# Routed experts by token lists of max8 rounds, in pairs on two column tiles, with results added into DRAM tables

### Which function is being tuned?

```python
E, I, K, G, TG, SCALE, C = 32, 176, 6, 8, 3, 16.0, 48
logits = x @ gate_w.T                                   # T tokens x 32 experts
# keep the best 3 of 8 groups of experts, zero the rest
probs = jax.nn.softmax(scores, axis=-1)
topk_w, topk_idx = jax.lax.top_k(probs, K); topk_w = topk_w * SCALE
pos = jnp.take_along_axis(jnp.cumsum(oh, axis=0) - 1, flat_e[:, None], axis=1)[:, 0]
slot = jnp.where(pos < C, flat_e * C + pos, E * C)      # an expert takes its first 48 tokens
buf = jnp.zeros((E * C + 1, h), x.dtype).at[slot].set(x[tok_idx])
gu = jnp.einsum('ech,ehf->ecf', buf[:E * C].reshape(E, C, h), w_gate_up)
g, u = jnp.split(gu, 2, axis=-1)
yb = jnp.einsum('eci,eih->ech', jax.nn.silu(g) * u, w_down)
out = jnp.einsum('tk,tkh->th', topk_w, y_pairs)         # y_pairs: yb at each token's slots
gu_s = x @ ws_gate_up; gs, us = jnp.split(gu_s, 2, axis=-1)
out = out + jax.nn.silu(gs) * us @ ws_down              # the shared expert
```

### Which lines change?

The expert lists are no longer made by one-hot matmuls. The chosen mask is turned by four transposes, so that a partition holds one expert over 512 tokens; it is multiplied by keys that fall with the token's number, and six rounds of max8, with match_replace between them, give each partition its first 48 tokens. Four small matmuls bring the four partitions of an expert side by side, and the same search over 192 columns gives the list. Empty slots point at spare rows.

The normed rows and the routing weights lie together in a DRAM table of 288 columns, and GpSimd gathers 16 tiles of 128 rows, one per pair of experts (64 rows each). The pair's matmuls run on two column tiles of 64, with the slots as the stationary side; the activation is turned by two transposes. ScalarE weights the result as it leaves PSUM, and an indirect DMA adds the 128 rows into two DRAM tables, one for either expert of a pair; each waits for the one before. The shared expert's down matmuls lie between those of the pairs, and VectorE adds them to the rows. The tables are zeroed at the start by DMA; at the end both are read back and added, and ScalarE normalises. Weights stream through a ring of eight pairs, all of which is filled ahead of the experts.

The diff, cut to its core:

```diff
+LANE = 64
+PAIRS = E // 2
+WR = 8
+XD = D + E
+ACCR = N + P
+ROUNDS = C // 8
...
+    x1_d = nc.dram_tensor("x1_rows", (ACCR, XD), F32, kind="Internal").ap()
+    acc_d = nc.dram_tensor("acc_rows", (2 * ACCR, D), F32, kind="Internal").ap()
...
+            sp.wait_ge(zeros_set, 1)
+            zero = pacc[:, :, :].rearrange("p b t -> p (b t)")
+            rows = acc_d.rearrange("(p r) d -> p (r d)", p=P)
+            for c0 in range(0, 2 * ACCR // P * D, 2 * T):
+                cn = min(2 * T, 2 * ACCR // P * D - c0)
+                sp.dma_start(rows[:, c0:c0 + cn], zero[:, 0:cn]).then_inc(zeros_out, 16)
+            sp.dma_start(x1_d[N:ACCR, :], zero[:, 0:XD]).then_inc(zeros_out, 16)
...
+            def expert_weights(p):
+                sp.dma_start(wgu[:, p % WR], wgu_v[:, 2 * p:2 * p + 2]).then_inc(ew_in[p % WR], 16)
+                sp.dma_start(wd[:, p % WR], wd_v[:, 2 * p:2 * p + 2]).then_inc(ew_in[p % WR], 16)
+            for p in range(WR):
+                if p in (1, 3):
+                    b = p // 2
+                    sp.wait_ge(x1_done, b + 1)
+                    sp.dma_start(x1_v[:, TT * b:TT * b + TT, 0:D], yacc[:, TT * b:TT * b + TT, :]).then_inc(x1_out, 16)
+                expert_weights(p)
+            sp.wait_ge(wts_done, 1)
+            sp.dma_start(x1_v[:, :, D:XD], wts[:, :, :]).then_inc(wts_out, 16)
+            for p in range(WR, PAIRS):
+                sp.wait_ge(ey_done, p - WR + 1)
+                expert_weights(p)
+            sp.wait_ge(added, 16 * PAIRS)
+            sp.wait_ge(sd_done, NT)
+            for k in range(NT // 2):
+                sp.dma_start(accA[:, 2 * k:2 * k + 2, :], accA_v[:, 2 * k:2 * k + 2, :]).then_inc(acc_in[k], 16)
+                sp.dma_start(accB[:, 2 * k:2 * k + 2, :], accB_v[:, 2 * k:2 * k + 2, :]).then_inc(acc_in[k], 16)
...
+            for m in range(4):
+                last = nc.tensor.transpose(ps[:, 3, P * m:P * m + P], sel[:, 4 * m:4 * m + 4, :].rearrange("p i e -> p (i e)"), ident[:, :])
+            last.then_inc(selt_done, 1)
...
-            pe.wait_ge(info_in, 1)
-            for i in range(NT):
-                pe.wait_ge(onehot_done, i + 1)
-                for q in range(3):
-                    last = mm(ps[0:NI, q, :], info[:, i, :], onehot[:, i, 512 * q:512 * q + 512], start=i == 0, stop=i == NT - 1)
-            last.then_inc(infot_done, 1)
...
+            pe.wait_ge(firsts_done, 1)
+            for r in range(4):
+                last = mm(ps[0:E, 2, C * r:C * r + C], ident[:, E * r:E * r + E], firsts[:, :], start=True, stop=True)
+            last.then_inc(merge_done, 1)
+            for n in range(SHARED_SECOND, SHARED_THIRD):
+                shared_up(n)
+            pe.wait_ge(lists_done, 1)
+            for u in range(2):
+                last = mm(ps[:, 3, 0:PAIRS], lists[:, 1 - u:3 - u, :].rearrange("e k c -> e (k c)"), lane[:, u, :], start=u == 0, stop=u == 1)
             last.then_inc(slot_done, 1)
...
+            def gate_up(p):
+                pe.wait_ge(ew_in[p % WR], 32 * (p // WR) + 32)
+                pe.wait_ge(xbt_read, KC * (p // 4) + KC)
+                if p == 0:
+                    pe.wait_ge(gu_read, SHARED_UNITS)
+                if p >= 2:
+                    pe.wait_ge(eact_done, p - 1)
+                for c in range(KC):
+                    for u in range(2):
+                        last = mm(ps[LANE * u:LANE * u + LANE, 4 + p % 2, 0:2 * FI], xbT[:, c, P * p + LANE * u:P * p + LANE * u + LANE],
+                                  wgu[:, p % WR, u, c, :], start=c == 0, stop=c == KC - 1, tile_position=(0, LANE * u))
                 last.then_inc(egu_done, 1)
...
+            def turn_act(p):
+                pe.wait_ge(eact_done, p + 1)
+                if p == 0:
+                    pe.wait_ge(xbt_read, 2 * KC)
+                else:
+                    pe.wait_ge(et_read, p)
+                for f in range(2):
+                    last = nc.tensor.transpose(ps[0:FH, 0, P * f:P * f + P],
+                                               actE[:, p % 2, FH * f:FH * f + FH], ident[:, :])
+                last.then_inc(et_done, 1)
+            def expert_down(p):
+                pe.wait_ge(et_read, p + 1)
+                if p >= 2:
+                    pe.wait_ge(ey_evac, p - 1)
+                for f in range(2):
+                    for u in range(2):
+                        last = mm(ps[LANE * u:LANE * u + LANE, 6 + p % 2, 0:D], actT[:, p % 2, f, LANE * u:LANE * u + LANE],
+                                  wd[:, p % WR, u, f, :], start=f == 0, stop=f == 1, tile_position=(0, LANE * u))
                 last.then_inc(ey_done, 1)
...
-            def combine(i, m0, m1):
-                for m in range(m0, m1):
-                    mm(ps[:, i % 4, 0:D], ohT[:, i, m, :], y_hi[:, m, :], start=m == 0, stop=False)
-                    last = mm(ps[:, i % 4, 0:D], ohT[:, i, m, :], y_lo[:, m, :], start=False, stop=m == SC - 1)
-                if m1 == SC:
-                    last.then_inc(comb_done, 1)
...
+            for n in range(2 * KC):
+                slots_turned(n)
+            gate_up(0)
+            for p in range(PAIRS):
+                if p + 1 < PAIRS:
+                    gate_up(p + 1)
+                turn_act(p)
+                if p < NT:
+                    shared_down(p)
+                expert_down(p)
...
+            def expert_out(p):
+                act.wait_ge(ey_done, p + 1)
+                if p >= 4:
+                    act.wait_ge(added, 16 * (p - 3))
+                for u in range(2):
+                    rows = slice(LANE * u, LANE * u + LANE)
+                    ins = nc.scalar.activation(ye[rows, p % 4, :], ps[rows, 6 + p % 2, 0:D], ACT.Copy,
+                                               scale=xg[rows, p, D + 2 * p + u:D + 2 * p + u + 1])
+                ins.then_inc(ey_evac, 1)
...
+            for n in range(SHARED_UNITS):
                 shared_product(n)
-            pool.wait_ge(posb_done, 1)
-            for k in range(len(HELPED)):
-                apart(HELPED[k])
-                if SHARED_FIRST + k <= SHARED_SECOND:
-                    shared_product(SHARED_FIRST + k)
-            for n in range(SHARED_FIRST + len(HELPED), SHARED_SECOND + 1):
-                shared_product(n)
-            pool.wait_ge(tok_done, 1)
+            pool.wait_ge(place_done, 2)
             pool.wait_ge(x1_out, 16 * B)
-            def gather(m):
-                nc.gpsimd.indirect_dma_start(xg[:, m, :], None, x1_d, bass.IndirectOffsetOnAxis(ap=toki[:, m:m + 1], axis=0)).then_inc(xg_in[m // 4], 16)
-            def add_shared(i):
-                pool.wait_ge(sd_read, i + 1)
-                nc.gpsimd.tensor_tensor(yacc[:, i, :], yacc[:, i, :], sdown[:, i % 4, :], ALU.add).then_inc(sd_added, 1)
-            for m in range(SC):
-                gather(m)
-                if m >= 4:
-                    add_shared(m - 4)
-            for n in range(SHARED_SECOND + 1, SHARED_UNITS):
-                shared_product(n)
-            for i in range(SC - 4, NT):
-                add_shared(i)
-            for i in range(NT):
-                pool.wait_ge(var2, i + 1)
-                nc.gpsimd.tensor_tensor(lnr[:, i:i + 1], lnv[:, i:i + 1], mhalf[:, 0:1], ALU.pow).then_inc(rln2, 1)
+            pool.wait_ge(wts_out, 16)
+            for p in range(PAIRS):
+                nc.gpsimd.indirect_dma_start(xg[:, p, :], None, x1_d, bass.IndirectOffsetOnAxis(ap=toki[:, p:p + 1], axis=0)).then_inc(xg_in[p // 4], 16)
+            for p in range(PAIRS):
+                pool.wait_ge(ey_evac, p + 1)
+                if p:
+                    pool.wait_ge(added, 16 * p)
+                nc.gpsimd.indirect_dma_start(acc_d, bass.IndirectOffsetOnAxis(ap=acci[:, p:p + 1], axis=0), ye[:, p % 4, :], None,
+                                             compute_op=ALU.add).then_inc(added, 16)
+            for k in range(NT // 2):
+                pool.wait_ge(var2, k + 1)
+                nc.gpsimd.tensor_tensor(lnr[:, 2 * k:2 * k + 2], lnv[:, 2 * k:2 * k + 2], mhalf[:, 0:2], ALU.pow).then_inc(rln2, 1)
...
+            counted(v.tensor_tensor(key[0][:, :], ps[:, 3, :], order[:, :], ALU.mult))
...
+            def first_eight(dst, keys):
+                for r in range(ROUNDS):
+                    counted(v.max(dst[:, 8 * r:8 * r + 8], keys[r % 2]))
+                    settle()
+                    if r + 1 < ROUNDS:
+                        counted(v.match_replace(keys[1 - r % 2], dst[:, 8 * r:8 * r + 8], keys[r % 2], -1.0))
+                        settle()
+            first_eight(firsts[:, :], (key[0][:, :], key[1][:, :]))
+            dve.sem_inc(firsts_done, 1)
+            v.tensor_tensor(wts[:, :, :], wts[:, :, :], rrow[:, :].unsqueeze(2).to_broadcast([P, NT, E]), ALU.mult).then_inc(wts_done, 1)
+            dve.wait_ge(merge_done, 1)
+            counted(v.tensor_copy(merge[0][:, :], ps[0:E, 2, 0:4 * C]))
+            settle()
```

(253 more changed lines are left out.)

206 lines of the change are left out of this document (30 added, 176 removed).

### What does the profiler show before the change?

The page is one execution under the profiler, slowest core; times in us unless marked ns, Lnnn a source line. Parts: engine busy times, 40 slices in busy tenths (PEclk is TensorE's granted clock), DMA queues, the critical chain, the costliest instruction groups (busy, mean ns, idle before and its releaser), DMA issues.

```text
span 1211.0 us, 22025 instructions
## 1 busy us (share of the span) xinstructions
PE 1122.9 (93%) x7071; PEld 914.2 (75%) x7071; DVE 991.7 (82%) x1395; ACT 681.8 (56%) x1111; POOL 796.3 (66%) x719
## 2 busy tenths in 40 slices
PE   4799999999999999999999999999998695899998
PEld 3588888887888888888778787888886552487788
DVE  3499999998999999999999989999998869525554
ACT  2476667676767677666667676767676141022200
POOL 1488787877778888888787877788887527160011
PEclk9899999999999999999999999999999778799999
DMA  4110000000000111010100000000100520019801
GB/s 156 44 37 22 32 22 30 26 26 26 26 26 26 32 38 35 17 35 22 30 22 30 26 26 26 26 26 26 39 23 1 156 95 0 14 44 245 223 28 53
DMA packets 42142, 55.67 MB, mean 46 GB/s; under 512 B 8864, under 2 KB 34816, under 8 KB 42112
## 3 DMA queue, kind: packets, MB, share of 16 engines
q1 hardware_dynamic: 36336, 49.49, 13.6%
q10 hardware_dynamic: 5200, 4.22, 1.2%
q0 software_dynamic: 576, 1.57, 0.5%
HBM read 49.37 MB, written 4.33 MB: 44 GB/s over the span
## 4 chain that ended last, share of the span: by engine, by line
PE 48%; DVE 30%; issue 14%; ACT 4%; DMA 2%; POOL 1%; DVEq 1%; SPq 0%; ACTq 0%; POOLq 0%
PE ps L356 11%; PE ps L358 9%; PE ps L357 9%; DVE prob_lo L1038 6%; DVE yacc L1114 5%; PE ps L618 4%; DVE vS_lo L1038 3%; PE ps L626 3%; DVE qhat_hi L1048 2%; PE ps L384 2%; ACT prob_hi L675 2%; PE ps L390 2%; DVE qhat_lo L1038 2%; PE ps L643 2%; PE ps L644 2%
## 5 line engine op out<-in xcount | busy, mean ns | idle before, releaser
L1038 DVE TENSOR_TENSOR prob_lo<-praw,prob_hi 128x1024 fp32r<-128x1024 f32 (+7 forms) x256 | 370.3, 1475 | 7.3 <-ACT prob_hi L675 7.0
L894 POOL TENSOR_TENSOR pacc<-pacc,praw 128x768 f32<-128x768 f32 (+2 forms) x192 | 268.0, 1396 | 12.8 <-POOL praw L879 9.2
L675 ACT ACTIVATE prob_hi<-praw 128x1024 fp32r<-128x1024 f32 (+7 forms) x256 | 170.7, 681 | 148.5 <-POOL praw L879 144.5
L879 POOL TENSOR_SCALAR_AFFINE_SELECT praw<-praw 128x128 f32<-128x128 f32 x256 | 136.6, 544 | 159.0 <-ACT praw L714 159.0
L708 ACT ACTIVATE praw<-ps,rstd 128x1024 f32<-128x1024 f32 (+7 forms) x256 | 188.5, 737 | 84.9 <-PE ps L358 46.4
L714 ACT ACTIVATE praw<-praw 128x1024 f32<-128x1024 f32 (+7 forms) x256 | 165.5, 672 | 0.0
L356 PE MATMUL ps<-qhat_hi,kT_hi 128*128 128x512 f32 (+3 forms) x384 | 138.6, 361 | 16.8 <-DVE qhat_lo L1038 15.8
L356 PE MATMUL ps<-prob_hi,vS_hi 128*128 128x512 f32 (+3 forms) x384 | 136.5, 356 | 5.0 <-DVE prob_lo L1038 5.0
L358 PE MATMUL ps<-qhat_hi,kT_lo 128*128 128x512 f32 (+3 forms) x384 | 134.1, 349 | 0.0
L357 PE MATMUL ps<-prob_lo,vS_hi 128*128 128x512 f32 (+3 forms) x384 | 133.3, 347 | 0.0
L357 PE MATMUL ps<-qhat_lo,kT_hi 128*128 128x512 f32 (+3 forms) x384 | 133.3, 347 | 0.0
(11 more groups left out here) (168 smaller groups left out, 2405.2 us busy)
## 6 DMA issues: line engine op xcount, KB each, us to landing
rqB<-rq_rows SPq DMA_DIRECT2D x32, 512.0 KB, 3.8
wgu<-in_wgu SPq DMA_DIRECT2D x32, 352.0 KB
wd<-in_wd SPq DMA_DIRECT2D x32, 176.0 KB
wraw<-in_wqkv SPq DMA_DIRECT2D x16, 256.0 KB, 3.7
wv<-in_wqkv SPq DMA_DIRECT2D x16, 128.0 KB, 2.1
woraw<-in_wo SPq DMA_DIRECT2D x16, 128.0 KB, 2.1
yacc<-in_x SPq DMA_DIRECT2D x1, 2048.0 KB, 14.2
x_rows<-yacc SPq DMA_DIRECT2D x2, 1024.0 KB, 7.9
```

Source lines behind the costliest of these rows:

```text
L675: return nc.scalar.activation(dst, src, ACT.Copy)
L879: nc.gpsimd.affine_select(out=diag, in_=diag, compare_op=ALU.is_ge, fill=0.0, base=0, pattern=[[1, P]], channel_multiplier=-1).then_inc(ma ...
L894: nc.gpsimd.tensor_tensor(pacc[:, b, P * j:T], before, raw, ALU.add).then_inc(pacc_done, 1)
L1038: v.tensor_tensor(dst, x_, hi.bitcast(F32), ALU.subtract).then_inc(done, 1)
```

### How fast was the old version?

| | us |
|---|---|
| median of three timed executions | 1210.62 |
| lowest, highest | 1206.24, 1211.33 |
| the profiled execution, own time | 1212.71 |
| the profiled execution, span | 1211.0 |

### What was expected?

The prediction took the chain behind the attention loop as the bound: first gate-up 1040 us, experts 83 (to 1123), read-back and stores 31 (to 1154), late start 5, span 1159, time about 1160; range 1120 to 1202.

### What happened to the run time?

The edit saved 3.3% of the run time.

The kernel after takes 1168.84 us (median of four, 1168.05 to 1169.86) against 1210.97 us: an estimated ratio of 0.9666, 95% interval 0.9635 to 0.9697. The profiled execution took 1168.05 us with a span of 1166.3 us, 44.7 us less than before (1211.0).

The account below looks back on a forecast made before the run.

Parts of the forecast that it names:

- Lists: Between expert choice and first gate-up: new searches give lists at about 1011 us, not 1053, and gate-up at about 1040.
- Experts: Expert pairs with their scatter-adds, from the first gate-up: 5.2 us a pair, 83 us in all, ending at 1123.
- End: Closing read-back and store: 4.2 MB read, 2.1 MB stored, 27 us at 236 GB/s plus some 4 us, ending at 1154.
- Start: Kernel start: 4.6 MB of zeros take 19 us behind the first loads, so the query norms' broadcast lands about 5 us late.
- The strongest way to a slower time: Expert stage: sixteen scatter-adds at 10 us each take 160 us, ending near 1236; chance of slower overall 0.08.

### Why was the prediction near in its sum and wrong in three of its steps?

The main cause of the 42 us: the experts start 48.3 us earlier (first gate-up 1035.7 us instead of 1084.0), most of it because the slots are known 20.0 us after the choice of experts instead of 61.0, and their stage including the adding up is 22.3 us shorter, which the read-back and its closing loop give back in part (25.9 us). The 1160 us predicted were 9 us short of the 1168.84 measured, and that it was so near is in part luck: terms that were 16.6 us too small stand against others that were 9.3 us too large.

**Lists: the size was right, partly by luck, and the reason incomplete.** The forecast had the choice of experts at 993 us as before, the lists at 1011, the first gate-up at about 1040. The choice came at 985.2, the slot matmul ended at 1005.3 and the gate-up started at 1035.7. From the choice to the gate-up 50.4 us were needed, not 47: one step left out is that TensorE finishes a unit of the shared expert (3.70 us) before it turns the mask. The 7.1 us by which the choice came earlier were not foreseen; eight normalisations ahead of it, 8.31 us beside GpSimd's setup in the kernel before, took 3.96 beside the smaller setup of the kernel after. The 14 us from the first gather to the gate-up came out (13.9), but for eight gathers landed and not four.

The search costs what the rows of single operations said: six max8 at 0.69 us and five replacements at 0.68, then the same over 192 columns at half of that. But the forecast took the 61 us of the old lists as the price of the old method. A good part was VectorE standing still beside GpSimd: one multiply took 20.2 us in the kernel before and 0.69 in the kernel after. With the old method kept, GpSimd's one-hot tiles given to VectorE and its setup delayed, the kernel took 1192.67 us, 16.5 us less than the kernel before. In the profiled executions that starts the experts 21.4 us earlier without any new lists; the other 27 of the 48 us are what the new lists give beyond it: 20.0 us from the choice to the slots where the old method still takes 49.3, some 5 us of them beside GpSimd's products. The Trainium skill (SBUF — State Buffer, Who interferes with whom) says that a VectorE instruction with two SBUF inputs and a GpSimd instruction that reads SBUF exclude each other. The trace agrees: the multiply reads two SBUF tensors and stood still beside GpSimd's reading operations, and the max8 rounds, with one SBUF input, kept 0.69 us beside the same GpSimd products.

**Experts: this step failed.** The forecast gave 5.2 us a pair from the first gate-up on, 83 us in all; measured are 97.0. TensorE was faster than the 5.2: where it sets the pace, the four matmuls of 352 columns took 1.19 us where one after another would be 2.4, so the column tiles run side by side, and a whole pair takes 3.85 us (the forecast had named 3.5 for this case and not used it). The chain of dependent adds into the DRAM tables set the pace instead: sixteen in 85.5 us, 5.3 on average, close to the 5.2 assumed. What was left out is the way from the first gate-up to the first add, 11.6 us, in which no add is under way: 4.4 us for the gate-ups of the first two pairs, at a mean granted clock of 0.57, and 3.5 us in which ScalarE and VectorE wait for what the profile calls another core or an unknown queue, in all four kernels with the new experts alike; the cause of this wait stays open. Two runs show that the chain is the limit: with two adds in flight, the odd pairs into tables that are neither zeroed nor read back, the kernel took 1146.35 us, 22.5 less, and without the weight loads beside the adds (half of the experts then have wrong weights) 1154.62 us, 14.2 less. An undisturbed add costs about 4.45 us from issue to issue (0.69 to issue, some 3.75 to land); beside the weight stream it was up to 9.5. The Trainium skill (DMA: Bandwidth & Descriptors, Queues, rings and completion order) says that each DMA engine takes turns between its queues, whole packets at a time; the slower landings of the adds, 8.75 us beside the weights, agree with it. No run here shows the packets' order.

**End: right in size, wrong in mechanism.** The forecast took 31 us from 6.3 MB read back and stored at 236 GB/s and 4 us behind them; measured are 33.6, and that the size fits is luck. The 236 GB/s were no ceiling: the row that they come from has the DMA engines busy 0.72 of the time, and the kernel before itself moved 300 GB/s from 954 to 979 us. The tables came in at up to 375 GB/s and were there some 17 us before the end. Of the 33.6 us only the first 3.5 are a wait for the read-back; the loop through VectorE and GpSimd, eight rounds mostly of 3.28 us, takes 26.2 (1136.2 to 1162.4), and the last tiles and their store 3.9. With the power on GpSimd hidden by another order, rounds took 2.73 us and the end 31.1; that kernel took 1165.52 us, too small a step to be told apart by times alone.

**Start: this step failed, with little weight.** The zeros were to delay the broadcast of the query norms by 5 us. The chain has that broadcast at 33.16 us, against 33.83 before: the DMA engines moved 320 GB/s over the first 29 us, not 236, and the last zeros landed at 29.0, before the broadcast came.

The terms add up: 14.0 us too little for the experts and 2.6 us for the end, 4.3 us too much up to the gate-up (1040 against 1035.7) and 5 us for a delay that did not come: 14.0 + 2.6 - 4.3 - 5 gives 7.3, the difference of the spans (1159 and 1166.3).

The strongest way to a slower time, adds of 10 us each, came near in two adds of sixteen (9.5 and 8.7 us from issue to issue) and only while weights flowed.

### What carries over to other kernels?

Before an old stage is replaced, look at its longest single instruction: here one of 20 us for work of 0.7 was a collision between engines, and part of it was had back by moving the neighbour's work (16.5 us of the kernel's time, together with a delay of GpSimd's setup). A chain of dependent DMAs has a period of issue plus landing that no engine's busy share shows; price it by the landing beside the traffic of its own stage, add the time until its first link, and look whether independent targets pay; here two chains took 22.5 us off, without the cost of zeroing and reading back the second tables. In a closing loop over tiles, place what waits for another engine behind the next tile's own work.

### What was not expected of the hardware?

- A VectorE multiply of 0.69 us waited 20.2 us, not for one GpSimd instruction but across a row of them (2.75 us and 1.26 us in turn, back to back): VectorE did not get its turn between two of GpSimd's. The run in which VectorE makes the one-hot tiles itself shows 0.68 us for it.
- The indirect add of 128 rows of 1 KB lands 3.6 to 3.9 us after issue when nothing else flows, and two in flight to different tables do not slow each other enough to be seen in the pace (3.85 us a pair, set by TensorE).
- Reads of the tables reached 375 GB/s, while the first 20 us of the kernel before had shown 236.
